# A two-layer vision transformer on one core: the later stages' weights are loaded and split in pieces during routing

## The chip, the core and the metric

The kernel runs on one core of one Trainium2 chip. The metric is the device time of one execution, in microseconds.

## The reference, cut to what matters

64 images of 196 patches and a class token (197 rows of 192 features) go through a patch embedding and two layers. Each layer is attention and a feed-forward, each added to its input and followed by a layernorm. The first feed-forward sends each token to one of four experts.

```python
h = _L0_tok_ref(x, ...)                                  # patches @ W.T + b, class token, + pos_embed
h = _layernorm(h + _L0_attn_ref(h, ...), axis=-1)        # 12 heads of 16
h = _layernorm(h + _L0_ffn_ref(h, ...), axis=-1)         # argmax of h @ Wg + bg picks 1 of 4 experts
h = _layernorm(h + _L1_attn_ref(h, sc_token, ...), axis=-1)
h = _layernorm(h + _L1_ffn_ref(h, ...), axis=-1)         # dense feed-forward + 3 small experts, top 2
```

All is float32 in the reference. The kernel multiplies in float16 pairs: a weight `w` is kept as `hi = float16(w)` and `lo = float16(w - hi)`, and a product is a sum of passes over the halves.

## The kernel before, in words

`vit_tower` runs six stages one after the other, each in a block of its own: all five engines meet at a barrier between two blocks. They are `setup`, `attention` of layer 0, `route`, `expert_ffn`, `attention` of layer 1 and `ffn`.

**Weights.** The helper `halves` in `vit_tower` allocates the tiles `hi` and `lo` of a weight and puts its load in one of two lists: `loads`, or `later` where `late` is true. `single` and `two_rows` put theirs in `loads`. Before the change `later` has two entries, the first feed-forward's `w1_0` (6144 columns) and `w2_0` (4608).

**`setup`.** SyncE first loads the float32 tables straight to their tiles (L83 to L87). Each float16 entry of `loads` goes into one of three stage buffers (L91); ScalarE converts it to `hi` (L109, L112), VectorE subtracts to get `lo` (L120). The load of entry n waits until the subtraction of entry n - 3 is done. The order before is: attention 0 (3456 columns, `lo` for 2304), `bv0` (192), attention 1 (3456), embedding (1152), `w1_1` (2304), `w2_1` (1152), `wg1` (96), `wup` (192). Two small stores fill the padding rows of `h` (L97), and VectorE adds two tables (L124).

**`attention` of layer 0.** The order of work per image is written out by hand in `ORDER`. SyncE loads the patches (`a_patch`, L358), ScalarE converts them (`a_ph`, L596), GpSimd subtracts (`a_pl`, L784), TensorE multiplies by the embedding. At the end of an image VectorE makes the layernorm's statistics, GpSimd scales twice (L821), and SyncE stores the two tiles of `h` (L371, L372). Beside this, ScalarE issues the loads of `later` before its first image (L555), converts both entries behind its last image (L631), and VectorE subtracts them behind its own last (L723).

**`route`.** 33 chunks of 384 tokens (12,672 rows, the last ones padding). Chunk n is loaded by SyncE into one of six buffers `rt_xtok` with two DMAs (L1283, L1284), as soon as the three scatters of chunk n - 6 have landed. TensorE transposes it (L1304), ScalarE copies both halves (L1343), TensorE makes the gate product (L1314), VectorE picks the expert (L1364 to L1373), TensorE ranks the tokens (L1324 to L1330), VectorE writes their places (L1379 to L1385), and GpSimd scatters the rows to their places in `grouped` with three indirect DMAs (L1426). In its step t TensorE does the transposes of chunk t + 2, the gate product of t + 1 and the rank of t; VectorE does the gate of t + 1 and the rank of t. Behind the last chunk VectorE makes the table of the experts' slots, and SyncE clears the ends of the regions (L1289).

Of the kernel before, what the change touches and what calls it, by code (L numbers as in the profile page):

```python
# [4 lines left out]
F32 = mybir.dt.float32  # L5
# [3 lines left out]
ALU = mybir.AluOpType  # L9
# [3 lines left out]
P = 128  # L13
E = 192
# [136 lines left out]
def attention(nc, layer, NB, src_d, dst_d, W, masks, ident, ident16, later, places, order, sem, sb, pb):  # L151
# [43 lines left out]
    later_raw = [sb(n_(f"later{n}"), [P, x[3]], F32) for n, x in enumerate(later)]  # L195
# [107 lines left out]
    weights_in, later_hi = sem(n_("weights_in")), sem(n_("later_hi"))  # L303
# [46 lines left out]
    with nc.Block() as block:  # L350
# [202 lines left out]
        def _(act):  # L553
            for raw, (src, hi_, lo_, size, rows) in zip(later_raw, later):
                act.dma_start(raw[:, :], src).then_inc(weights_in, 16)  # L555

# [71 lines left out]
            if later:  # L628
                act.wait_ge(weights_in, 16 * len(later))
            for raw, (src, hi_, lo_, size, rows) in zip(later_raw, later):  # L630
                nc.scalar.activation(hi_, raw[:, :], ACT.Copy).then_inc(later_hi, 1)  # L631

        @block.vector
        def _(dve):
# [86 lines left out]
            for n, (raw, (src, hi_, lo_, size, rows)) in enumerate(zip(later_raw, later)):  # L721
                dve.wait_ge(later_hi, n + 1)
                nc.vector.tensor_tensor(lo_, raw[:, :], hi_, ALU.subtract)  # L723
# [494 lines left out]
def route(nc, NC, src_d, sorted_d, place_d, W, ident, rc_d, tri_d, ones_d, table, places, sem, sb, pb):  # L1218
# [3 lines left out]
    RING = 6  # L1222
    rc = sb(n_("rc"), [P, NEXP + 2 * SLOTS_X], F32)
# [39 lines left out]
    const_in = sem(n_("const_in"))  # L1263
    C_REG, C_STEP, C_SLOT = slice(0, NEXP), slice(NEXP, NEXP + SLOTS_X), slice(NEXP + SLOTS_X, NEXP + 2 * SLOTS_X)
# [6 lines left out]
    with nc.Block() as block:  # L1271

        @block.sync
        def _(sp):
            sp.dma_start(rc[:, :], rc_d).then_inc(const_in, 16)
            sp.dma_start(tri[:, :], tri_d).then_inc(const_in, 16)
            sp.dma_start(ones[:, :], ones_d).then_inc(const_in, 16)
            for t in steps:
                n = t + 2
                if n < NC:  # L1280
                    i = n % RING
                    wait(sp, scattered[i], 16 * CT * (n // RING))
                    sp.dma_start(xtok[i][:, :, 0:E], view(src_d, n)).then_inc(loaded[i], 16)  # L1283
                    sp.dma_start(xtok[i][:, :, E:256], view(src_d, n)[:, :, EA:E]).then_inc(loaded[i], 16)  # L1284
            sp.wait_ge(table_ready, 1)
            for e in range(NEXP):
                end = sp.value_load(table[0:1, 2, e:e + 1], min_val=0, max_val=NEXP * REGION - 4 * CHUNK)
                for c in range(CT if e < NEXP - 1 else 4 * CT):
                    sp.dma_start(sorted_d[bass.ds(end + c * P, P), :], zero[:, :].bitcast(I32)).then_inc(cleared, 16)  # L1289
            sp.wait_ge(turned, 3)  # L1290
            sp.dma_start(place_d[:, :].rearrange("(c p) o -> c (p o)", p=P), place_t[0:NC * CT, :]).then_inc(kept, 16)
            sp.wait_ge(kept, 16)
            sp.wait_ge(cleared, 16 * (NEXP + 3) * CT)
# [42 lines left out]
        @block.scalar  # L1336
        def _(act):
            for n in range(NC):
                for a in range(2):
                    act.wait_ge(xT_done, 2 * n + a + 1)  # L1340
                    if a == 0:
                        wait(act, gate_done, n - 1)
                    nc.scalar.activation(xT[n % 2][:, a, :], X[a][:, :], ACT.Copy).then_inc(xT_ready, 1)  # L1343

        @block.vector
        def _(dve):
# [11 lines left out]
            for t in steps:  # L1358
# [16 lines left out]
                if t >= 0:  # L1375
# [12 lines left out]
                    dve.wait_ge(place_ready, t + 1)  # L1388

# [314 lines left out]
def vit_tower(nc, NB, a, out):  # L1704
# [7 lines left out]
    with ExitStack() as whole:  # L1712
# [31 lines left out]
        for n in range(2):  # L1744
            w = {}
            w["wh"], w["wl"] = halves(f"attn{n}", a[f"wattn{n}"], [P, 3, 2 * NG * P + 2 * E], lo_tiles=2)
            w["bqk"] = single(f"bqk{n}", a[f"bqk{n}"], [P, 2 * NG])
            if n == 0:
                w["bv2"] = two_rows("bv0", a["bv0"], [P, 1, E])
            w["bo"] = single(f"bo{n}", a[f"bo{n}"], [P, E])  # L1750
            wa.append(w)
# [7 lines left out]
        for n, ne in ((0, NEXP), (1, 1)):  # L1759
            w = {}  # L1760
            w["w1h"], w["w1l"] = halves(f"w1_{n}", a[f"w1_{n}"], [P, 2 + n, ne * KD * P], late=n == 0, lo_tiles=2)
            w["w2h"], w["w2l"] = halves(f"w2_{n}", a[f"w2_{n}"], [P, ne * KD, E], late=n == 0)
            w["b1"] = single(f"b1_{n}", a[f"b1_{n}"], [P, ne * KD])
            w["b2"] = single(f"b2_{n}", a[f"b2_{n}"], [P, ne, E])
            if n == 0:
                w["wg"] = single("wg0", a["wg0"], [P, 2, NEXP])
            else:
                w["wgh"], w["wgl"] = halves("wg1", a["wg1"], [P, 3, 32], lo_tiles=2)
# [16 lines left out]
        phase(lambda sem, sb, pb: attention(nc, 0, NB, None, scratch[0], wa[0], masks, ident, ident16, later, None,  # L1785
                                            ORDER[0], sem, sb, pb), clear=True)
        phase(lambda sem, sb, pb: route(nc, NC, scratch[0], grouped[0], place_d, wf[0], ident, a["rc"],
# [3 lines left out]
        phase(lambda sem, sb, pb: attention(nc, 1, NB, grouped[1], scratch[1], wa[1], masks, ident, ident16, [], places,  # L1791
# [106 lines left out]
```

## Time and profile before

| what | value |
|---|---|
| median of three runs | 3482.71 us (3482.55 to 3487.35) |
| the profiled execution's own time | 3481.77 us |
| its span, first to last instruction | 3480.0 us |
| TensorE (matmul) busy | 3027.6 us, 87% |
| VectorE busy | 2419.6 us, 70% |
| ScalarE busy | 2165.3 us, 62% |
| GpSimd busy | 1762.7 us, 51% |
| mean granted TensorE clock | 0.933 of 2.4 GHz |
| DMA, mean | 47 GB/s |

The span is what one profiled execution shows between its first and its last instruction; its own time is that of the same execution as the runs are timed. Busy shares are averages over six stages, each of which has a limit of its own. Everywhere below, PE is TensorE, PEld its weight loads, DVE VectorE, ACT ScalarE, POOL GpSimd, SP SyncE, and SPq or ACTq a DMA issue on that engine's queue; L123 is line 123 of the kernel before.

### The profile page before, as it was taken

The page shows a single profiled execution, that of the slowest core. Times are in us where ns is not written, and L with a number is a line of the kernel's source. Part 1 is how long each engine was busy: PE and PEld are TensorE (multiplying, and loading weights), DVE is VectorE, ACT ScalarE, POOL GpSimd, SP SyncE. Part 2 cuts the span into 40 slices and gives each one's busy share as a digit, 9 for nine tenths or more (in the row PEclk, how much of TensorE's full clock was granted, in tenths as well). Part 3 has the DMA queues.
Part 4 walks back from the last instruction along what each step waited for, and adds up shares of the span by engine and source line. Part 5 has one row for each costly group of instructions (what it writes and reads, how often), then busy time and mean ns, then how long its engine had stood idle before and what let it go on. Part 6 is the DMA issues. An engine that isn't in the chain of part 4 may idle for free. (4 is left out here: it accounts for less than half of the span.)

```text
span 3480.0 us, 117897 instructions
## 1 busy us (share of the span) xinstructions
PE 3027.6 (87%) x42770; PEld 2283.9 (66%) x42771; DVE 2419.6 (70%) x5797; ACT 2165.3 (62%) x3872; POOL 1762.7 (51%) x2405
## 2 busy tenths in 40 slices
PE   3999999999996969999588888888888888688887
PEld 2777777777775947777366666666666666466666
DVE  3777777777773446666477777777777777466666
ACT  3777777777763246666266666666666666566665
POOL 1666666666665722222355555555555555445454
PEclk9999999999995579999699999999999999899999
DMA  5111111111113632222000000000000000011111
GB/s 184 41 48 52 49 47 52 49 47 52 51 32 102 189 89 70 71 71 69 17 19 16 20 16 16 16 20 16 16 16 20 17 16 17 23 41 41 47 41 44
DMA packets 168169, 162.15 MB, mean 47 GB/s; under 512 B 57422, under 2 KB 152497, under 8 KB 167441
## 3 DMA queue, kind: packets, MB, share of 16 engines
q1 hardware_dynamic: 140174, 129.41, 12.6%
q0 software_dynamic: 14992, 25.98, 2.4%
q10 hardware_dynamic: 12915, 5.56, 0.6%
q8 instruction: 59, 0.97, 0.1%
q14 instruction: 29, 0.24, 0.0%
HBM read 101.78 MB, written 59.13 MB: 46 GB/s over the span
## 5 line engine op out<-in xcount | busy, mean ns | idle before, releaser
L684 DVE TENSOR_REDUCE a_nmax<-a_F 69x2 f16<-69x786 f32 (+3 forms) x1152 | 1104.5, 979 | 353.0 <-PE a_F L487 201.3
L588 ACT ACTIVATE a_p<-a_S 128x788 f32<-128x788 f32 (+2 forms) x1152 | 884.8, 821 | 243.6 <-PE a_S L443 235.9
L397 PE MATMUL a_F<-a_xs,sb_attn_hi 128*128 128x197 f16 x2313 | 420.9, 266 | 12.0 <-DVE a_nmax L684 5.0
L748 POOL TENSOR_TENSOR a_settle<-a_settle 1x1 f32<-1x1 f32 x577 | 105.5, 183 | 637.2 <-DVE a_otok L698 255.0
L458 PE MATMUL a_F<-a_p,a_v 128*32 128x197 f32 (+1 forms) x6144 | 359.7, 350 | 0.2 <-DVE a_xtok L651 0.2
L397 PE MATMUL a_F<-a_xs,sb_attn_lo 128*128 128x197 f16 x1542 | 355.0, 265 | 0.0
L487 PE MATMUL a_F<-a_kq 32*128 32x197 f16 (+1 forms) x1536 | 210.7, 269 | 92.8 <-DVE a_nmax L684 62.0
L397 PEld LDWEIGHTS a_F<-a_xs,sb_attn_hi 128*128 128x128 f16 x2313 | 234.5, 103 | 67.2 <-issue 30.2
L821 POOL TENSOR_SCALAR a_h<-a_r,a_mv,a_rstd 128x192 f32<-128x192 f32 (+1 forms) x256 | 266.5, 1042 | 0.1
L809 POOL TENSOR_TENSOR a_xres<-a_xtok,sb_bo 128x384 f32<-128x384 f32 x128 | 128.4, 1003 | 246.5 <-DVE a_r L705 246.5
L487 PEld LDWEIGHTS a_F<-a_kq 32*128 32x128 f16 (+1 forms) x1536 | 82.1, 99 | 254.3 <-DVE a_nmax L684 134.2
L506 PE MATMUL a_F<-sb_wtok_hi,a_ph 128*69 128x192 f16 (+1 forms) x768 | 192.8, 251 | 60.0 <-POOL a_pl L784 48.5
L567 ACT ACTIVATE a_kq<-a_F,sb_masks 128x394 f16<-128x394 f32 (+1 forms) x128 | 64.8, 506 | 278.3 <-PE a_F L397 278.3
L458 PEld LDWEIGHTS a_F<-a_p,a_v 128*32 128x32 f32 (+1 forms) x6144 | 171.1, 114 | 98.2 <-issue 24.3
L443 PE MATMUL a_S<-a_kq 32*128 32x197 f16 (+1 forms) x6144 | 227.3, 254 | 2.9 <-ACT a_p L588 2.8
L1635 DVE TENSOR_TENSOR x_hl<-x_hid,x_hh 128x384 f16<-128x384 f32 x216 | 122.4, 567 | 134.4 <-ACT x_hh L1599 130.5
L1131 DVE TENSOR_TENSOR f_hl<-f_hid,f_hh 128x384 f16<-128x384 f32 x198 | 119.6, 604 | 118.9 <-ACT f_hh L1044 115.4
L487 PE MATMUL a_F<-a_kqs,a_kq 32*128 32x196 f16 (+1 forms) x1536 | 200.2, 255 | 0.0
L1696 POOL TENSOR_TENSOR x_rstd<-x_ve,x_mhalf 128x3 f32<-128x3 f32 x36 | 40.3, 1120 | 304.0 <-DVE x_ve L1664 304.0
L1595 ACT ACTIVATE x_hid<-x_U,sb_b 128x384 f32<-128x384 f32 x216 | 125.6, 581 | 106.2 <-PE x_U L1528 94.7
L506 PE MATMUL a_F<-sb_wtok_hi,a_pl 128*69 128x192 f16 (+1 forms) x768 | 190.8, 248 | 0.0
L506 PE MATMUL a_F<-sb_wtok_lo,a_ph 128*69 128x192 f16 (+1 forms) x768 | 190.7, 248 | 0.0
(245 smaller groups left out, 8718.4 us busy)
## 6 DMA issues: line engine op xcount, KB each, us to landing
a_patch<-xp SPq DMA_DIRECT2D x64, 591.0 KB, 3.8
x_xtok<-grouped SPq DMA_DIRECT2D x36, 384.0 KB, 3.3
h<-a_h SPq DMA_DIRECT2D x128, 96.0 KB
grouped<-x_h SPq DMA_DIRECT2D x36, 288.0 KB, 2.3
rt_xtok<-h SPq DMA_DIRECT2D x33, 288.0 KB, 3.1
f_xtok<-h SPq DMA_DIRECT2D x33, 288.0 KB, 3.0
out<-f_h SPq DMA_DIRECT2D x33, 288.0 KB, 2.4
h<-a_h SPq DMA_DIRECT2D x128, 51.8 KB
```

What stands on the lines that cost most here:

```text
L397: ins = nc.tensor.matmul(out, l, rr, start=n == 0, stop=n == len(pairs) - 1, skip_group_check=True)
L443: ins = nc.tensor.matmul(S[0:m, h, kt * NT:kt * NT + NT], ks, part(kq[k], queries, heads_of(h), g, 0, NT), start=kt == 0 and keys == K1, s ...
L458: ins = nc.tensor.matmul(out[32 * h:32 * h + 32, 0:NT], v[0:m, kt, HG * g + h, :], probs[(k * U + g * BG + b) % SETS][kt][0:m, h, :], star ...
L487: ins = nc.tensor.matmul(out[:, hh, 0:NT] if own else out[:, hh, NT:NKEYS], part(kq[k], Q1, heads_of(h), which, t0, m), keys(h, which) if ...
L506: ins = nc.tensor.matmul(out[0:m, 0:E], x[:, kk, t0:t0 + m], w[:, kk, :], start=kk == 0 and third == 0, stop=kk == KD - 1 and third == 2)
L588: ins = nc.scalar.activation(probs[(k * U + idx) % SETS][kt][0:m, :, :], S[0:m, :, kt * NT:kt * NT + NT], ACT.Exp, scale=scale)
L684: ins = nc.vector.tensor_reduce(out=dst, in_=src, op=ALU.max, axis=AX.X, negate=True)
L809: ins = pool.tensor_tensor(xres[k][:, :, :], xtok[k][:, :, 0:E], W["bo"][:, :].unsqueeze(1).broadcast_to([P, 2, E]), ALU.add)
L821: ins = pool.tensor_scalar(hout[k][0:m, tt, :], r[0:m, tt, :], mv[0:m, tt, 0:1], rstd[0:m, tt:tt + 1], ALU.subtract, ALU.mult)
L1131: nc.vector.tensor_tensor(hl[n % 3][:, :], hid[n % 2][:, :], hh[n % 3][:, :], ALU.subtract).then_inc(hl_ready, 1)
L1595: nc.scalar.activation(hid[n % 2][:, :], U[n % 2][:, :], ACT.Gelu, bias=W["b1"][:, bass.ds(e * KD + n, 1)]).then_inc(gelu_done, 1)
L1635: nc.vector.tensor_tensor(hl[n % 3][:, :], hid[n % 2][:, :], hh[n % 3][:, :], ALU.subtract).then_inc(hl_ready, 1)
```

## The change

Five weights more are `late`: attention 1 and the second feed-forward's three; with `w1_0` and `w2_0` that makes six entries of `later`, 17,760 columns. They are taken out of `setup` and out of the first attention and go to `route`. There each is cut into pieces of at most 768 columns, 25 in all, and there are four buffers `raw` of 768 columns. SyncE issues piece p behind the token load of chunk p, once the conversion and the subtraction of piece p - 4 are done; ScalarE converts it behind the copies of chunk p + 1; VectorE subtracts it behind the rank work of chunk p. Three pieces have no `lo` half.

```diff
 def attention(...):
-            for raw, (src, hi_, lo_, size, rows) in zip(later_raw, later):
-                act.dma_start(raw[:, :], src).then_inc(weights_in, 16)
...
-            if later:
-                act.wait_ge(weights_in, 16 * len(later))
-            for raw, (src, hi_, lo_, size, rows) in zip(later_raw, later):
-                nc.scalar.activation(hi_, raw[:, :], ACT.Copy).then_inc(later_hi, 1)
...
-            for n, (raw, (src, hi_, lo_, size, rows)) in enumerate(zip(later_raw, later)):
-                dve.wait_ge(later_hi, n + 1)
-                nc.vector.tensor_tensor(lo_, raw[:, :], hi_, ALU.subtract)
...
 def route(...):
+    WRING, WCOLS = 4, 768
+    pieces = []
+    for src, hi, lo, size, _ in weights:
+        for c in range(0, size, WCOLS):
+            m, most = min(WCOLS, size - c), lo.shape[1]
+            pieces.append((src[:, c:c + m], hi[:, c:c + m], lo[:, c:min(c + m, most)] if c < most else None, m))
+    raw = [sb(n_(f"raw{i}"), [P, WCOLS], F32) for i in range(WRING)]
+    with_lo = lambda p: sum(x[2] is not None for x in pieces[:max(0, p)])
...
                     sp.dma_start(xtok[i][:, :, E:256], view(src_d, n)[:, :, EA:E]).then_inc(loaded[i], 16)
+                p = t + 2
+                if p < len(pieces):
+                    wait(sp, weight_hi, p - WRING + 1)
+                    wait(sp, weight_lo, with_lo(p - WRING + 1))
+                    sp.dma_start(raw[p % WRING][:, 0:pieces[p][3]], pieces[p][0]).then_inc(raw_in[p % WRING], 16)
...
                     nc.scalar.activation(xT[n % 2][:, a, :], X[a][:, :], ACT.Copy).then_inc(xT_ready, 1)
+                p = n - 1
+                if 0 <= p < len(pieces):
+                    act.wait_ge(raw_in[p % WRING], 16 * (p // WRING + 1))
+                    nc.scalar.activation(pieces[p][1], raw[p % WRING][:, 0:pieces[p][3]], ACT.Copy).then_inc(weight_hi, 1)
...
                     dve.wait_ge(place_ready, t + 1)
+                    if t < len(pieces) and pieces[t][2] is not None:
+                        dve.wait_ge(weight_hi, t + 1)
+                        m = pieces[t][2].shape[1]
+                        nc.vector.tensor_tensor(pieces[t][2], raw[t % WRING][:, 0:m], pieces[t][1][:, 0:m],
+                                                ALU.subtract).then_inc(weight_lo, 1)
...
 def vit_tower(...):
-            w["wh"], w["wl"] = halves(f"attn{n}", a[f"wattn{n}"], [P, 3, 2 * NG * P + 2 * E], lo_tiles=2)
+            w["wh"], w["wl"] = halves(f"attn{n}", a[f"wattn{n}"], [P, 3, 2 * NG * P + 2 * E], late=n == 1,
+                                          lo_tiles=2)
...
-            w["w1h"], w["w1l"] = halves(f"w1_{n}", a[f"w1_{n}"], [P, 2 + n, ne * KD * P], late=n == 0, lo_tiles=2)
-            w["w2h"], w["w2l"] = halves(f"w2_{n}", a[f"w2_{n}"], [P, ne * KD, E], late=n == 0)
+            w["w1h"], w["w1l"] = halves(f"w1_{n}", a[f"w1_{n}"], [P, 2 + n, ne * KD * P], late=True, lo_tiles=2)
+            w["w2h"], w["w2l"] = halves(f"w2_{n}", a[f"w2_{n}"], [P, ne * KD, E], late=True)
...
-                w["wgh"], w["wgl"] = halves("wg1", a["wg1"], [P, 3, 32], lo_tiles=2)
+                w["wgh"], w["wgl"] = halves("wg1", a["wg1"], [P, 3, 32], late=True, lo_tiles=2)
```

How the rows of an engine stand is told at three places. The first is SyncE in setup, behind its float32 loads; `stage` is a stage buffer, `wattn` the attention weights, `w_1` the second feed-forward's. Before:

```order
L91 DMA stage<-wattn 128x3456
L91 DMA stage<-bv 128x192
L91 DMA stage<-wattn 128x3456
L91 DMA stage<-wtok 128x1152
L91 DMA stage<-w_1 128x2304
L91 DMA stage<-w_1 128x1152
L91 DMA stage<-wg 128x96
L91 DMA stage<-wup 128x192
L97 DMA h<-pos 64x192 x2
```

Now:

```order
L91 DMA stage<-wattn 128x3456
L91 DMA stage<-bv 128x192
L91 DMA stage<-wtok 128x1152
L91 DMA stage<-wup 128x192
L97 DMA h<-pos 64x192 x2
```

Four loads are gone, and `wup` moved from the eighth place to the fourth, the first that waits for a stage buffer.

The second is SyncE at the head of routing, where `rt_xtok` is a token buffer and `h` the tokens. Before:

```order
L1277 DMA rt_ones<-ones 128x128
L1283 DMA rt_xtok<-h 128x3x192
L1284 DMA rt_xtok<-h 128x3x64
L1283 DMA rt_xtok<-h 128x3x192
L1284 DMA rt_xtok<-h 128x3x64
L1283 DMA rt_xtok<-h 128x3x192
L1284 DMA rt_xtok<-h 128x3x64
```

Now, with `rt_raw` a buffer for a piece:

```order
L1276 DMA rt_ones<-ones 128x128
L1282 DMA rt_xtok<-h 128x3x192
L1283 DMA rt_xtok<-h 128x3x64
L1288 DMA rt_raw<-wattn 128x768
L1282 DMA rt_xtok<-h 128x3x192
L1283 DMA rt_xtok<-h 128x3x64
L1288 DMA rt_raw<-wattn 128x768
```

A piece stands behind each chunk's two token loads, and the next chunk's loads stand behind the piece and its waits.

The third is VectorE in a step of routing. Now:

```order
L1387 TENSOR_TENSOR rt_at<-rt_R,rt_base 128x12
L1389 TENSOR_TENSOR rt_at<-rt_at,rt_chosen 128x12
L1390 TENSOR_TENSOR rt_base<-rt_base,rt_R 128x4
L1393 TENSOR_REDUCE rt_place<-rt_at 128x3
L1400 TENSOR_TENSOR sb_attn_lo<-rt_raw,sb_attn_hi 128x768
L1372 TENSOR_TENSOR rt_lg<-rt_G,sb_bg 128x12
L1375 TENSOR_REDUCE rt_top<-rt_lg 128x3
```

The subtraction of a piece stands between a chunk's places and the gate of the next but one; before, the row of the places is followed by that of the gate.

## Rows read from the trace of the kernel before

**Rows 1.** The page: span, and busy time, share and instructions of each engine.
```profile
span 3480.0 us, 117897 instructions
PE 3027.6 (87%) x42770; PEld 2283.9 (66%) x42771; DVE 2419.6 (70%) x5797; ACT 2165.3 (62%) x3872; POOL 1762.7 (51%) x2405
```

**Rows 2.** Timeline of setup: start, duration in us, engine, line, instruction [idle before <- releaser].
```profile
18.42 2.56 DVE L120 TENSOR_TENSOR sb_attn_lo<-stage,sb_attn_hi 128x2304 f16<-128x2304 f32 x1 [18.42 <-ACT sb_attn_hi L112]
...
21.01 0.33 SPq L91 DMA_DIRECT2D stage<-wtok  x1
...
26.32 1.36 DVE L120 TENSOR_TENSOR sb_wtok_lo<-stage,sb_wtok_hi 128x1152 f16<-128x1152 f32 x1 [0.97 <-ACT sb_wtok_hi L112]
...
31.84 0.33 SPq L91 DMA_DIRECT2D stage<-wup  x1
32.21 1.29 SPq L97 DMA_DIRECT2D h<-pos  x2
...
33.77 0.45 ACT L109 ACTIVATE sb_wup<-stage,sb_masks 128x192 f16<-128x192 f32 x1 [1.88 <-DMA stage<-wup]
...
35.47 30.89 SPq L358 DMA_DIRECT2D a_patch<-xp  x4
35.47 0.09 POOL L727 MEMSET a_settle<- 1x5 f32 x1 [34.99 <-POOLq L79]
```

**Rows 3.** The patches: the first's conversion, weights' issue (timeline), and landing times (tile).
```profile
35.48 0.89 ACTq L555 DMA_DIRECT2D a_later<-w  x2
...
44.12 1.19 ACT L596 ACTIVATE a_ph<-a_patch 128x1182 f16<-128x1182 f32 x1 [9.89 <-DMA a_patch<-xp]
...
DMA to landing us min/median/max: 3.6/3.8/15.8
```

**Rows 4.** Timeline of the first attention's end, with the previous image's scaling.
```profile
1053.73 1.99 POOL L821 TENSOR_SCALAR a_h<-a_r,a_mv,a_rstd 128x192 f32<-128x192 f32 x2
...
1058.72 9.25 ACT L631 ACTIVATE sb_w_hi<-a_later 128x6144 f16<-128x6144 f32 x2
...
1063.57 12.72 POOL L821 TENSOR_SCALAR a_h<-a_r,a_mv,a_rstd 128x192 f32<-128x192 f32 x2
1064.06 11.43 DVE L723 TENSOR_TENSOR sb_w_lo<-a_later,sb_w_hi 128x6144 f16<-128x6144 f32 x2 [1.55 <-ACT sb_w_hi L631]
1076.31 0.35 SPq L371 DMA_DIRECT2D h<-a_h  x1
...
1079.93 0.36 SPq L1275 DMA_DIRECT2D rt_rc<-rc  x1
```

**Rows 5.** Windows: start:end, length, PE, PEld, DVE, ACT, POOL busy (count), PEclk, DMA share, GB/s.
```profile
1079.93:1243.03 163.10, 131.51 (x793) 129.78 (x793) 59.71 (x381) 32.41 (x66) 95.91 (x103) 0.50 0.58 178
...
1099.00:1205.00 106.00, 103.07 (x626) 102.22 (x625) 43.96 (x288) 25.53 (x52) 75.13 (x79) 0.50 0.63 191
10.00:15.00 5.00, 0.00 (x0) 0.00 (x0) 0.00 (x0) 0.31 (x1) 0.00 (x0) 1.00 0.98 400
```

**Rows 6.** Waits of PE in routing: who waited for whom, us, times, longest.
```profile
PE rt_X L1304 <- DMA rt_xtok<-h: 27.8, 9, 23.8
```

**Rows 7.** Timeline of routing's last chunks.
```profile
1205.60 0.96 POOL L1426 DMA_INDIRECT grouped<-rt_xtok,rt_place  x1 [0.30 <-issue]
...
1208.91 0.37 SPq L1283 DMA_DIRECT2D rt_xtok<-h  x1
...
1212.52 1.52 PE L1304 MATMUL rt_X<-sb_ident,rt_xtok 128*128 128x128 f32 x6
1212.64 0.17 DVE L1364 TENSOR_TENSOR rt_lg<-rt_G,sb_bg 128x12 f32<-128x12 f32 x1 [2.06 <-PE rt_G L1314]
...
1214.42 0.16 DVE L1385 TENSOR_REDUCE rt_place<-rt_at 128x3 uint32<-128x12 f32 x1
...
1222.60 0.96 POOL L1426 DMA_INDIRECT grouped<-rt_xtok,rt_place  x1 [0.30 <-DVE rt_place L1385]
1222.83 0.31 DVE L1395 TENSOR_TENSOR rt_over<-rt_count,rt_rc 128x144 f32<-128x144 f32 x1
```

**Rows 8.** Tile rt_xtok: scatters (duration ns min/median/max), and the landing of its loads.
```profile
L1426 POOL DMA_INDIRECT grouped<-rt_xtok,rt_place x99: 954/960/1231, 1097.1 to 1228.9; - x99
...
DMA to landing us min/median/max: 2.4/3.0/4.5
```

More of the change, by code:

```diff
@@ L148, with attention @@
 }
-def attention(nc, layer, NB, src_d, dst_d, W, masks, ident, ident16, later, places, order, sem, sb, pb):
+def attention(nc, layer, NB, src_d, dst_d, W, masks, ident, ident16, places, order, sem, sb, pb):
     L0 = layer == 0
@@ L194, in attention @@
     place = None if L0 else [sb(n_(f"place{i}"), [P, 2], U32) for i in range(2)]
-    later_raw = [sb(n_(f"later{n}"), [P, x[3]], F32) for n, x in enumerate(later)]
     if not L0:
@@ L1215, in _, with route @@
             run(pool, body)
-def route(nc, NC, src_d, sorted_d, place_d, W, ident, rc_d, tri_d, ones_d, table, places, sem, sb, pb):
+def route(nc, NC, src_d, sorted_d, place_d, W, weights, ident, rc_d, tri_d, ones_d, table, places, sem, sb, pb):
     n_ = lambda s: f"rt_{s}"
     RING = 6
+    WRING, WCOLS = 4, 768
[4 more added lines that the diff above has]
+            pieces.append((src[:, c:c + m], hi[:, c:c + m], lo[:, c:min(c + m, most)] if c < most else None, m))
+    assert len(pieces) < NC
+    raw = [sb(n_(f"raw{i}"), [P, WCOLS], F32) for i in range(WRING)]
+    with_lo = lambda p: sum(x[2] is not None for x in pieces[:max(0, p)])
     rc = sb(n_("rc"), [P, NEXP + 2 * SLOTS_X], F32)
@@ L1263, in route @@
     const_in = sem(n_("const_in"))
+    raw_in = [sem(n_(f"raw_in{i}")) for i in range(WRING)]
+    weight_hi, weight_lo = sem(n_("weight_hi")), sem(n_("weight_lo"))
     C_REG, C_STEP, C_SLOT = slice(0, NEXP), slice(NEXP, NEXP + SLOTS_X), slice(NEXP + SLOTS_X, NEXP + 2 * SLOTS_X)
@@ L1784, in vit_tower @@
                                         (pos, tokb, wa[0]["addend"]), scratch, a["pos"], NB * NT))
-        phase(lambda sem, sb, pb: attention(nc, 0, NB, None, scratch[0], wa[0], masks, ident, ident16, later, None,
+        phase(lambda sem, sb, pb: attention(nc, 0, NB, None, scratch[0], wa[0], masks, ident, ident16, None,
                                             ORDER[0], sem, sb, pb), clear=True)
-        phase(lambda sem, sb, pb: route(nc, NC, scratch[0], grouped[0], place_d, wf[0], ident, a["rc"],
+        phase(lambda sem, sb, pb: route(nc, NC, scratch[0], grouped[0], place_d, wf[0], later, ident, a["rc"],
                                         a["tri"], a["ones"], table, places, sem, sb, pb))
@@ L1790, in vit_tower @@
                                              ident, sem, sb, pb))
-        phase(lambda sem, sb, pb: attention(nc, 1, NB, grouped[1], scratch[1], wa[1], masks, ident, ident16, [], places,
+        phase(lambda sem, sb, pb: attention(nc, 1, NB, grouped[1], scratch[1], wa[1], masks, ident, ident16, places,
                                             ORDER[1], sem, sb, pb))
```

1 line of the change is left out of this document (removed).

## The prediction

> **What bounds the kernel now.** I read the page first, then the windows of the stages, then the timeline at the two ends of the first attention and inside routing. The whole program spans 3480.0 us, with TensorE busy 87% of it [rows 1]; the six stages run one after the other with a barrier between them, so what an edit is worth is read where its stage ends, and an edit in one stage shifts all that follows. Setup is 0 to 35.47 us: TensorE has no work there, and the stage ends with whatever weight is split last [rows 2]. The first attention is 35.47 to 1079.93. Its end is two GpSimd instructions, their store and the store's landing [rows 4]. Routing is 1079.93 to 1243.03, with the granted clock at 0.50, that is 1.2 GHz, from its first to its last window [rows 5]. In the steady part, 1099 to 1205 us, TensorE runs 626 instructions; a chunk has 24 (6 transposes, 12 gate products, 6 rank products), so that is 26.1 chunks at 4.06 us, of which TensorE is busy 103.07/26.1 = 3.95. It is nearly the bound, but not alone: apart from the 23.8 us before its first transpose it waits 4.0 us in 8 places for token loads [rows 6]. Those loads wait on a ring of six buffers: chunk 26's third scatter is issued at 1205.60, SyncE starts chunk 32's load at 1208.91, and its transposes start at 1212.52, almost as the load lands [rows 7]. So two loops have the same period here, TensorE's 3.95 and the ring's, and a delay d in the ring's loop costs about d/6 per chunk.
>
> **Setup loses 10.8 us.** Gone are the loads, conversions and subtractions of the second attention's weights, of the second feed-forward's two matrices and of its router. The stage ring has three buffers, so the embedding weight, third in the new order, is issued at once instead of at 21.01, and lands under the first weight's work. The only load left that waits is `wup`: it waits for the first subtraction, which ends at 18.42 + 2.56 = 20.98, and so is issued at 21.01, where the embedding weight's load was. From its issue to its conversion takes 33.77 - 31.84 = 1.93, and from there to the next stage 35.47 - 33.77 = 1.70 [rows 2]. New end: 21.01 + 1.93 + 1.70 = 24.64, so 10.8 us less. Next late: the two pad stores behind it take 1.29 + about 2 us to land, from 21.4 that is 24.7, a tie; VectorE's embedding split (1.36) is over by 22.7. The first weight may land up to 1 us earlier, as less stands beside it. Bounds 10.3 to 11.8.
>
> **The first attention starts 4.3 us sooner.** Its first patch is issued at 35.47 [rows 2] and lands so late that the conversion starts at 44.12, 8.65 us after, because 5.5 MB of weights are issued on ScalarE's queue at the same moment; over the 64 patches the landing is 3.6 / 3.8 / 15.8 us at least, in the median and at most [rows 3]. With the weights gone I take 4.3, since the second patch still follows 0.4 us behind the first. Bounds for the gain 8.65 - 5.1 = 3.5 and 8.65 - 3.6 = 5.0. All else in the prologue is a chain behind this conversion.
>
> **The first attention ends 10.7 us sooner.** At its end VectorE's two subtractions (11.43) run beside GpSimd's two last scalings of `h`, and these take 12.72 instead of the 1.99 that the same pair took at 1053.73 [rows 4]. ScalarE's conversions (9.25) go too, but they were not on the path. Without them the pair ends at 1063.57 + 1.99 = 1065.56, the store goes out 0.02 later as now, and the next stage starts 3.62 after it, at 1069.2 instead of 1079.93. Bounds 10.2 and 11.0.
>
> The Trainium skill (SBUF — State Buffer, section "SBUF: two separate sides") says that a VectorE instruction with two SBUF inputs and a GpSimd instruction that reads SBUF lock each other out for a whole instruction. The trace agrees, by the 12.72 above.
>
> **Routing takes 25 pieces.** They are 5 + 8 + 6 + 3 + 2 + 1 pieces of at most 768 columns, one a chunk, done by chunk 24 of 33. Each adds:
> - ScalarE: one conversion. 10752 columns take 9.25 us [rows 4], so 768 take 0.66 and a fixed part, under 0.95. ScalarE works 25.53/26.1 = 0.98 us a chunk [rows 5]: hidden, if the piece has landed, and it was issued about 3 chunks ahead.
> - VectorE, in 22 of them: one subtraction, 0.96 us (1.36 for 1152 columns, 2.56 for 2304 [rows 2]). It stands behind the rank work, where VectorE then waits 2.06 us for the next gate product [rows 7]: hidden with 1 us left.
> - SyncE: one issue, about 0.4 us (0.33 to 0.37 for one [rows 2, 7]), with waits for the conversion and subtraction of the piece four back. Behind this wait stands the next token load. Place 29 is written at 1214.42; the subtraction behind it would end near 1215.6 and the piece be issued by 1216.1. The ring would release the load behind it at 1208.91 + 2 x 3.95 = 1216.8 [rows 7]. So the new wait ends first, by 0.7 us: nothing.
> - the DMA engines: 393 KB. At 400 GB/s and a share of 0.98 that is 0.96 us of all sixteen. They are busy 0.63 x 4.06 = 2.6 us a chunk [rows 5], so 3.5 of 4.06 afterwards: not a bound, but the token load now often has a piece just ahead of it in the same queue, and the scatters share the engines. I take 0.5 us on the load and 0.3 on the scatter; together 0.8/6 = 0.13 per chunk, 3.3 us over 25. Bounds: nothing, and 0.96 on each, 0.32 per chunk or 8.0 us.
>
> At the head, the load of chunk 1 now goes out 0.4 us later, behind piece 0 (up to 0.96). It was already waited for, so the delay shifts everything: +1.4, bounds 0.4 and 2.0. Routing in all: +4.7, bounds +0.4 to +10.
>
> **Sum.** -10.8 - 4.3 - 10.7 + 3.3 + 1.4 = -21.1. The profiled execution took 3481.77 us (0.9 below the median of the three runs, 3482.71), so 3460.7. A measurement of this kernel can tell about 0.2%, 7 us, from no change.
>
> **The rivals.**
> - *GpSimd is locked out (0.17).* The piece's subtraction has two SBUF inputs and starts just when GpSimd takes the place and issues its scatters. GpSimd needs 3 x (0.96 + 0.30) = 3.8 us a chunk; with 0.96 of blocking it needs 4.74, 0.68 over 4.06, in 22 chunks 15.0 us; it would be the bound and hide the ring's 3.3. Time: 3481.8 - 25.8 + 1.4 + 15.0 = 3472.4. For it: the pair at the attention's end. Against it: the scatter issued at 1222.60 takes its 0.96 while VectorE's comparison of two SBUF tiles runs inside it at 1222.83, unslowed [rows 7], and of 99 scatters the shortest, median and longest take 954, 960 and 1231 ns [rows 8], the longest being the first. The skill's rule on that port, read as covering the scatter's read of its index, gives this rival's 3472.
> - *Routing pays almost nothing (0.10).* The pieces fill the DMA engines' gaps. Time 3481.8 - 25.8 + 0.4 = 3456.4, or 3454 with the upper bounds of the savings.
> - *Token loads queue behind pieces (0.04), slower than before.* A patch did land 15.8 us after its issue, when weights were queued [rows 3]; loads land in 3.0, at most 4.5 [rows 8]. With 12 us more in the ring's loop, 2.0 per chunk, 50 us: 3507. It decides from 7.5 us in the loop: (25.8 - 1.4 + 7)/25 = 1.26 per chunk. Against it: that queue held 5.5 MB, here it is 0.39 at a time, and total load stays under the period.
> - *The attention's end does not shorten (0.02)*: another instruction is late there. Time 3460.7 + 10.7 = 3471.4. Against it: behind 1063.57 the timeline has only this pair and the work that goes [rows 4].
>
> **How the numbers follow.** The forecast has 0.67. Range 3452 to 3475: down to the cheap rival with the savings at their upper bounds, up over the lock-out. Faster by over 0.2% (below 3474.8): the forecast, the cheap rival, the short ending and seven tenths of the lock-out, with some doubt kept back, 0.88. Within 0.2%: 0.08. Slower: 0.04.
>
> **What would show it.** Right: the first patch issued at 24 to 25 us and converted 4 to 4.6 later; GpSimd's last pair of the attention at 2.0; routing 165 to 171 us long instead of 163.1, with a chunk at 4.1 to 4.3; scatters still 960 ns; SyncE's waits in routing mostly for scatters. Wrong: scatters of over 1.2 us behind a subtraction or gaps of over 0.5 between them (the lock-out); ScalarE or VectorE waiting for pieces; token loads landing after 5 us. If the clock in routing leaves 1.2 GHz, my 3.95 is not TensorE's time any more.

## The result and the profile after

The change takes the median from 3486.39 us (3482.55 to 3487.35) to 3469.90 us (3467.32 to 3476.07), six runs each; three of the six before are those of the table ahead. The medians differ by 16.5 us. The ratio, 0.9956 with a 95% interval of 0.9944 to 0.9967, is taken over all the runs and stands for 15.3 us less, between 11.5 and 19.5. The profiled execution took 3467.32 us with a span of 3465.5, which is 14.5 less than the span before [rows 1]. The forecast was 21.1 less, so the time foretold was 6.6 us too low by the spans; the measured time is inside the range. On both sides of routing the time moved as foretold; inside routing it did not.

**Setup and the first patch.** Timeline of the changed kernel (columns as in [rows 2]):

```profile
20.68 0.33 SPq L91 DMA_DIRECT2D stage<-wup  x1
...
22.51 0.45 ACT L109 ACTIVATE sb_wup<-stage,sb_masks 128x192 f16<-128x192 f32 x1 [3.05 <-DMA stage<-wup]
...
24.30 0.81 SPq L356 DMA_DIRECT2D a_patch<-xp  x2
...
28.21 1.19 ACT L591 ACTIVATE a_ph<-a_patch 128x1182 f16<-128x1182 f32 x1 [5.25 <-DMA a_patch<-xp]
```

`wup` goes out at 20.68 and is converted 1.83 later, and the first patch is issued at 24.30 instead of 35.47 [rows 2]: 11.17 off. It is converted 3.91 us after its issue, where it had been 8.65 [rows 3]: 4.74 off.

**The end of the first attention** (timeline of the changed kernel):

```profile
1048.35 2.00 POOL L809 TENSOR_SCALAR a_h<-a_r,a_mv,a_rstd 128x192 f32<-128x192 f32 x2
1050.37 0.34 SPq L369 DMA_DIRECT2D h<-a_h  x1
...
1054.10 0.35 SPq L1274 DMA_DIRECT2D rt_rc<-rc  x1
```

GpSimd's last pair takes 2.00 instead of 12.72 [rows 4], and routing starts 3.73 behind the store. It starts at 1054.10 instead of 1079.93: 25.83 saved up to here, against 25.8 foretold.

**Routing** then gives 9.98 of it back: its windows are the whole stage, its steady part, and sixty us of that for comparison with the experiments (columns as in [rows 5]):

```profile
1054.10:1227.18 173.08, 131.87 (x793) 129.91 (x793) 79.64 (x403) 49.48 (x91) 103.72 (x103) 0.50 0.73 220
1073.00:1165.00 92.00, 80.40 (x486) 79.47 (x486) 50.88 (x239) 33.94 (x60) 66.04 (x62) 0.50 0.87 255
1100.00:1160.00 60.00, 52.24 (x319) 51.48 (x319) 34.63 (x158) 22.27 (x39) 43.22 (x41) 0.50 0.89 262
```

The stage is 173.08 us instead of 163.10. In 92 us TensorE runs 486 instructions, 20.25 chunks at 4.54 us instead of 4.06, and is busy 80.40/20.25 = 3.97 of each, as before. So it waits more; its work has not grown. The changed kernel's waits of PE in routing, as in [rows 6], then those of SP (L39 is a helper that waits for a semaphore), then the tile `rt_xtok`, as in [rows 8]:

```profile
PE rt_X L1308 <- DMA rt_xtok<-h: 27.5, 15, 13.2
```

```profile
SPq L1282 <- DMA grouped<-rt_xtok,rt_place: 51.9, 24, 4.4
SPq L39 <- DVE sb_w_lo L1400: 29.4, 15, 4.4
```

```profile
L1439 POOL DMA_INDIRECT grouped<-rt_xtok,rt_place x99: 957/963/1838, 1072.3 to 1213.8; - x99
...
DMA to landing us min/median/max: 2.4/4.3/5.5
```

Leaving out the first wait, TensorE waits 14.3 us for token loads instead of 4.0 [rows 6]. The landing times of this view, 4.3 us instead of 3.0 [rows 8], pool token loads and scatters; by themselves the loads land in 4.3 instead of 3.1, and the scatters, from their issue, in 4.0 instead of 2.6 (medians of those whose landing the profile tells, 22 of 66 loads and 15 of 99 scatters in the changed kernel). The median scatter's issue is as short as before, but the longest now takes 1.84, and the mean is 1041 ns against 962 (99 scatters in 103.1 and 95.3 us). Two places of the timeline show how they lengthen:

```profile
1094.32 0.16 DVE L1393 TENSOR_REDUCE rt_place<-rt_at 128x3 uint32<-128x12 f32 x1
...
1094.57 0.96 DVE L1400 TENSOR_TENSOR sb_w_lo<-rt_raw,sb_w_hi 128x768 f16<-128x768 f32 x1
1094.76 1.61 POOL L1439 DMA_INDIRECT grouped<-rt_xtok,rt_place  x1 [0.36 <-DVE rt_place L1393]
...
1101.74 0.96 POOL L1439 DMA_INDIRECT grouped<-rt_xtok,rt_place  x1 [0.30 <-issue]
...
1102.30 0.96 DVE L1400 TENSOR_TENSOR sb_w_lo<-rt_raw,sb_w_hi 128x768 f16<-128x768 f32 x1
1103.01 1.09 POOL L1439 DMA_INDIRECT grouped<-rt_xtok,rt_place  x1 [0.30 <-issue]
```

VectorE writes the places, goes straight on to the piece's subtraction, and GpSimd's first scatter, started 0.19 us into it, ends 0.84 after it. In the second place the scatter at 1101.74 was already running when the subtraction started, and takes its 0.96; the next one starts 0.71 into the subtraction and takes 1.09, so that it ends 0.84 after it too. So the length of a scatter understates the hold. 19 of the 99 scatters start inside a subtraction; the very first ends 1.10 us after the subtraction's end, all others 0.83 to 0.88. In a chunk with a subtraction the third scatter therefore ends 4.42 us after the places instead of 3.77 (medians).

The later stages differ by 1.3 us in the sum, and between all the runs told of here the `expert_ffn` stage alone, untouched in each, lies between 412.1 and 417.1 us. So the experiments are read by routing's own length (163.1 before, 173.1 after) and by the time from the start of the first transpose to that of the last, called the **chunk span** (the gaps below and the 1.1 us within the last chunk): 129.1 before, 139.7 after, so 10.6 more. Each chunk span is that of one profiled execution, and a difference of 1 to 2 us between two of them isn't told from chance (experiment 6 shows why). The medians are given too, but 2 or 3 us can't be told by them. One execution of experiment 10 was in a slower state, at 3538.67 us, and is left out of its ratio.

Between those transposes, the gaps from chunk to chunk (worked out from the starts of the first transposes of each chunk in the timeline) are, for the kernel before and after:

```
before  2.62 3.75 3.89 3.89 3.90 3.89 3.89 4.12 4.32 4.50 4.05 3.92 3.89 3.90 4.31 3.92
        3.89 4.03 3.91 3.96 4.68 4.29 3.91 3.90 3.89 4.37 4.73 3.91 3.89 3.94 3.99 3.91
after   3.62 3.76 3.89 3.89 4.96 5.75 3.91 3.90 3.89 5.87 4.81 3.91 3.90 4.55 5.84 3.91
        3.90 4.20 5.75 4.49 3.92 4.42 5.44 3.96 3.91 3.89 3.90 3.89 4.29 3.92 4.35 3.97
```

3.89 is TensorE's own pace. The extra comes in lumps with every fifth or fourth chunk: the ring of six buffers falls behind and TensorE waits for a load. The head (the first gap) costs 1.0 of the 10.6.

### The profile page after: what moved, and what is told of

Read it like the earlier page. It is cut to its first block and busy times, and to the rows that moved or that the text cites. A ratio compares the mean times of both kernels' runs of the same rounds, so it can differ in the third digit from the quotient of the medians.

```text
span 3465.5 us, 117972 instructions
## 1 busy us (share of the span) xinstructions
PE 3027.3 (87%) x42770; PEld 2282.7 (66%) x42771; DVE 2422.3 (70%) x5813; ACT 2166.8 (63%) x3891; POOL 1763.0 (51%) x2405
## 5 line engine op out<-in xcount | busy, mean ns | idle before, releaser
L809 POOL TENSOR_SCALAR a_h<-a_r,a_mv,a_rstd 128x192 f32<-128x192 f32 (+1 forms) x256 | 256.4, 1002 | 0.1
```

What stands on the lines that cost most here:

```text
L809: ins = pool.tensor_scalar(hout[k][0:m, tt, :], r[0:m, tt, :], mv[0:m, tt, 0:1], rstd[0:m, tt:tt + 1], ALU.subtract, ALU.mult)
```

## The experiments

The theory at the start was that the pieces' loads cost most of the ten us, by lengthening the loop through the six token buffers. The rivals were the lock-out of GpSimd by the pieces' subtractions, and SyncE's waits for piece buffers, behind which token loads stand.

**1. No lock-out.** The low halves are made by ScalarE with one input.

```diff
                     nc.scalar.activation(pieces[p][1], raw[p % WRING][:, 0:pieces[p][3]], ACT.Copy).then_inc(weight_hi, 1)
+                    if pieces[p][2] is not None:
+                        m = pieces[p][2].shape[1]
+                        nc.scalar.activation(pieces[p][2], raw[p % WRING][:, 0:m], ACT.Copy).then_inc(weight_lo, 1)
...
-                    if t < len(pieces) and pieces[t][2] is not None:
-                        dve.wait_ge(weight_hi, t + 1)
-                        m = pieces[t][2].shape[1]
-                        nc.vector.tensor_tensor(pieces[t][2], raw[t % WRING][:, 0:m], pieces[t][1][:, 0:m],
-                                                ALU.subtract).then_inc(weight_lo, 1)
```

> In routing each piece's low half is written by ScalarE with a second copy of the raw piece instead of VectorE's subtraction, so the low halves are wrong in value and right in size. The loads and all waits stay. Routing took 173.1 us in the changed kernel and 163.1 before. If the 10 us are the lock-out (subtractions with two SBUF inputs that hold scatters back), scatters are all near 0.96 us again and routing falls to 163 to 165. If they are the token loads that land later beside the pieces (4.3 us in the median instead of 3.0), scatters are short again and routing stays at 170 to 172. If both count, 167 to 169.

Its scatters (tile `rt_xtok`):

```profile
L1437 POOL DMA_INDIRECT grouped<-rt_xtok,rt_place x99: 954/960/1230, 1071.0 to 1209.6; - x99
```

No scatter is long any more, so the subtraction was what held them. The chunk span is 136.5, 3.2 less than after; routing takes 170.5, as was expected for the loads alone. The median is 3469.35, ratio 0.9961 (0.9947 to 0.9975), which can't tell 3 us. The hold is real, and its price is the smaller part. What is gone is the hold and not VectorE's time: in the changed kernel VectorE waits another 0.81 us or more for the next gate product behind every subtraction.

**2. No piece loads**, conversions and subtractions kept.

```diff
-                p = t + 2
-                if p < len(pieces):
-                    wait(sp, weight_hi, p - WRING + 1)
-                    wait(sp, weight_lo, with_lo(p - WRING + 1))
-                    sp.dma_start(raw[p % WRING][:, 0:pieces[p][3]], pieces[p][0]).then_inc(raw_in[p % WRING], 16)
...
+            for r in raw:
+                pool.memset(r[:, :], 0.0).then_inc(raw_in[0], 1)
...
-                    act.wait_ge(raw_in[p % WRING], 16 * (p // WRING + 1))
+                    act.wait_ge(raw_in[0], WRING)
```

> The 25 loads of pieces are left out; the four buffers are zeroed once, and conversions and subtractions run as in the changed kernel, so the weights are zero. Only ScalarE's and VectorE's work stays in routing. If the 10 us are the lock-out, routing stays at 171 to 173 and there are some 16 scatters of 1.1 to 1.8 us; if they are the loads or SyncE's new waits, token loads land in 3.0 us again and routing is 163 to 165. If both count, 166 to 169.

The chunk span is 131.4, 8.3 less; routing takes 165.3, the median is 3459.58, ratio 0.9927 (0.9910 to 0.9944). The long scatters stay (up to 1838 ns), and in its window TensorE has most of its share back:

```profile
1100.00:1160.00 60.00, 57.26 (x347) 56.82 (x346) 37.34 (x172) 24.86 (x44) 45.24 (x44) 0.50 0.63 191
```

57.26 busy and a DMA share of 0.63, where the changed kernel has 52.24 and 0.89. The loads are the larger part. SyncE's waits and issues for the pieces went with them; experiments 3 and 7 take these apart.

**3. Eight piece buffers** instead of four, so that SyncE doesn't wait for a conversion or subtraction.

```diff
-    WRING, WCOLS = 4, 768
+    WRING, WCOLS = 8, 768
```

> Eight buffers for pieces instead of four, so SyncE's waits for conversions and subtractions are over long before. If SyncE's wait in front of the next token load makes part of the 10 us, routing gets shorter by 2 us or more (171 or less); if it ends before the ring of token buffers would release the load anyway, as the prediction has it, routing stays within 1 us of 173.

Its waits for subtractions are gone from the list and become waits for scatters (90.3 us instead of 51.9). The chunk span is 138.3, routing 171.6, the median 3466.09, ratio 0.9948 (0.9931 to 0.9965). The new wait costs 1.3 by these two chunk spans, which is within what two profiles differ by; it is small here, with six token buffers. Experiment 11 shows that it isn't with eight.

**4. Eight token buffers** in the changed kernel, and **5.** the same in the kernel before.

```diff
 def route(...):
-    RING = 6
+    RING = 8
```

> Eight token buffers in routing instead of six, all else as in the changed kernel. If the ring's loop is the bound (4.54 us times 6 = 27.2 us, over 8 that is 3.4), the chunk goes back to TensorE's own 3.95 or 4.0 and routing to 161 to 164. If GpSimd is the bound because of the lock-out (3.8 + 0.65 = 4.45 us a chunk), routing stays at 170 to 173. If the DMA engines are the bound (share 0.87 now), it stays there too and the share rises above 0.9.

> The kernel before with eight token buffers in routing instead of six. If the ring's loop takes part in setting routing's 4.06 us a chunk (TensorE's own is 3.95), routing falls from 163.1 by some 3 to 4 us, to 159 to 160, and the waits for token loads inside it go from 4.0 us to near nothing. If TensorE alone sets it, it stays at 163.

In the changed kernel the chunk span falls to 131.2 and routing to 164.6, just above the 161 to 164 expected, though the DMA engines are busier than ever (the window of 4, then that of 5):

```profile
1100.00:1160.00 60.00, 56.90 (x344) 56.30 (x343) 36.05 (x168) 24.49 (x44) 45.79 (x43) 0.50 0.93 276
```

```profile
1100.00:1160.00 60.00, 60.00 (x369) 60.00 (x369) 25.70 (x169) 15.20 (x31) 44.57 (x47) 0.50 0.64 199
```

In these 60 us the transfers are as slow as in the changed kernel (medians: token loads land in 4.4 against 4.3, scatters in 4.5 against 4.7) and 8.5 us are back: what costs is not a late transfer as such, but that it is late in a loop of six. In the kernel before, the two buffers more make TensorE busy in all of the 60 us, with a chunk span of 123.9, 5.2 less, and routing takes 157.8 where 159 to 160 was expected: there the ring already cost 5. The medians are 3463.97, ratio 0.9946 (0.9930 to 0.9963), and 3475.77, ratio 0.9985 (0.9976 to 0.9994). In 4 SyncE now stands at the subtractions instead, 46.1 us in 16 waits and 12.7 in 3.

**6. Neither loads nor lock-out**, the diffs of 1 and 2 together, timed once. It asks if the two parts add up.

> Both left out: no loads of pieces, and the low half written by ScalarE instead of VectorE's subtraction. Left in routing are 47 ScalarE copies. If the two causes are all there is, routing is 162 to 164, as in the kernel before (163.1). If ScalarE's conversions cost something by themselves, or the code of more instructions does, 165 or more.

The chunk span is 127.5, routing 161.4, the time 3453.45. From 2 to this, the lock-out costs 3.9; from 1 to this, the loads cost 9.0; from after to 2 and to 1 it was 8.3 and 3.2. They add up within a microsecond, and ScalarE's copies by themselves cost nothing that can be seen. 127.5 is even 1.6 under the kernel before, which does less; of this 0.5 is the first gap, 2.08 where that one's is 2.62, and the rest is not explained. So two profiles can differ by this much for no reason known here.

**7. Pieces on ScalarE's queue**, eight piece buffers. Is it that a token load stands behind a piece in the same queue?

```diff
-    WRING, WCOLS = 4, 768
+    WRING, WCOLS = 8, 768
...
-                p = t + 2
-                if p < len(pieces):
-                    wait(sp, weight_hi, p - WRING + 1)
-                    wait(sp, weight_lo, with_lo(p - WRING + 1))
-                    sp.dma_start(raw[p % WRING][:, 0:pieces[p][3]], pieces[p][0]).then_inc(raw_in[p % WRING], 16)
...
+                p = n + 2
+                for p in (range(3) if n == 0 else (n + 2,)):
+                    if p < len(pieces):
+                        wait(act, weight_hi, p - WRING + 1)
+                        wait(act, weight_lo, with_lo(p - WRING + 1))
+                        act.dma_start(raw[p % WRING][:, 0:pieces[p][3]], pieces[p][0]).then_inc(raw_in[p % WRING], 16)
```

> The pieces' loads are issued by ScalarE instead of SyncE, with eight piece buffers (so to be held against the run with eight piece buffers on SyncE: routing 171.6, loads landing in 3.5 to 3.7 us). If token loads are late because a piece stands just ahead in the same queue, they land in 3.0 to 3.2 again and routing falls to 165 to 168. If they are late because all queues share the sixteen DMA engines, landing and routing stay (170 to 173).

The chunk span is 137.7 against 138.3 in experiment 3, routing 171.0 against 171.7; the median is 3466.64, ratio 0.9963 (0.9950 to 0.9976). In the sum the queue makes no difference. At the head it does: with no piece ahead of chunk 1's load the first gap is 2.05 instead of 3.72, and the later gaps give most of it back. In the Trainium skill (DMA: Bandwidth & Descriptors, section "Issuing engines are not separate DMA queues") transfers started by different engines run on the same sixteen engines and interleave. By that rule this run should come out as experiment 3 but for the head, and it does, within 0.6 us in all. It also says how the pieces reach the scatters, which are issued by GpSimd: they share the engines.

**8. Fourteen pieces**: the weights of the second attention and of the second feed-forward, its router's with them, are split in setup again.

```diff
-            w["wh"], w["wl"] = halves(f"attn{n}", a[f"wattn{n}"], [P, 3, 2 * NG * P + 2 * E], late=n == 1,
+            w["wh"], w["wl"] = halves(f"attn{n}", a[f"wattn{n}"], [P, 3, 2 * NG * P + 2 * E],
...
-            w["w1h"], w["w1l"] = halves(f"w1_{n}", a[f"w1_{n}"], [P, 2 + n, ne * KD * P], late=True, lo_tiles=2)
-            w["w2h"], w["w2l"] = halves(f"w2_{n}", a[f"w2_{n}"], [P, ne * KD, E], late=True)
+            w["w1h"], w["w1l"] = halves(f"w1_{n}", a[f"w1_{n}"], [P, 2 + n, ne * KD * P], late=n == 0, lo_tiles=2)
+            w["w2h"], w["w2l"] = halves(f"w2_{n}", a[f"w2_{n}"], [P, ne * KD, E], late=n == 0)
...
-                w["wgh"], w["wgl"] = halves("wg1", a["wg1"], [P, 3, 32], late=True, lo_tiles=2)
+                w["wgh"], w["wgl"] = halves("wg1", a["wg1"], [P, 3, 32], lo_tiles=2)
```

> One part of the change alone: only the first feed-forward's two weights (14 pieces) go to routing, the second attention's and second feed-forward's are back in setup. Setup should be 35.5 us again, the first attention should keep its earlier start and its short end (15.5 us less in all), and routing should cost about 14/25 of the 10 us, 5 to 6. Total about 3472, 3 us over the changed kernel. If the cost of routing does not go with the number of pieces, it is 8 or more above the changed kernel or below it.

The two ends came as foretold: setup ends at 35.01, the first patch is converted 4.06 later, and routing starts 16.2 us earlier than in the kernel before (15.5 expected). Routing takes 171.2, 8.1 more than before for 14 pieces, where in proportion to the pieces it had been 5.6 (10 x 14/25). That was a miss. The median is 3476.86, ratio 0.9977 (0.9967 to 0.9988). The gaps show where:

```
        3.52 3.76 3.89 3.90 5.92 4.80 3.91 4.51 5.46 5.43 3.91 4.47 4.94 5.14 3.91 3.90
        3.89 3.89 3.89 4.43 4.99 3.91 3.89 3.90 3.89 4.44 3.91 3.89 3.89 4.41 3.91 4.03
```

What goes beyond 3.89 in each, summed over the third to the sixteenth gap, is 9.6 here, 8.5 in the changed kernel and 1.9 in the kernel before; over the last sixteen it is 2.9, 6.0 and 3.0. So in the changed kernel too the early pieces cost more than the late ones: 6.6 of 9.6, though nine of the last sixteen gaps still have a piece beside them. Fourteen of 25 pieces would be 5.4 of the 9.6, so this explains 1.2 us, about half of the miss. Why the same chunks cost 7.7 in this kernel and 6.6 in the changed one is open.

**9. Both rings at eight, and no lock-out by another way**: the piece is copied to PSUM by ScalarE, and VectorE subtracts from there.

```diff
-    RING = 6
+    RING = 8
...
-    WRING, WCOLS = 4, 768
+    WRING, WCOLS = 8, 768
...
+    rawp = pb(n_("rawp"), [P, 1024], F32)
...
+                    if pieces[p][2] is not None:
+                        m = pieces[p][2].shape[1]
+                        wait(act, weight_lo, with_lo(p))
+                        for c in range(0, m, 512):
+                            k = min(512, m - c)
+                            ins = nc.scalar.activation(rawp[:, c:c + k], raw[p % WRING][:, c:c + k], ACT.Copy)
+                        ins.then_inc(weight_ps, 1)
...
+                        dve.wait_ge(weight_ps, with_lo(t + 1))
...
-                        nc.vector.tensor_tensor(pieces[t][2], raw[t % WRING][:, 0:m], pieces[t][1][:, 0:m],
-                                                ALU.subtract).then_inc(weight_lo, 1)
+                        for c in range(0, m, 512):
+                            k = min(512, m - c)
+                            ins = nc.vector.tensor_tensor(pieces[t][2][:, c:c + k], rawp[:, c:c + k],
+                                                          pieces[t][1][:, c:c + k], ALU.subtract)
+                        ins.then_inc(weight_lo, 1)
```

> The changed kernel with eight token buffers, eight piece buffers, and the subtraction's raw operand in PSUM (ScalarE copies it there, one copy more per piece), so VectorE has one SBUF input. If the routing cost is the ring's loop, made longer by late loads and by held scatters, routing falls to 159 to 162, all scatters are near 0.96 us, and the total is 3452 to 3456. If the DMA engines or ScalarE's added 0.8 us a chunk set a bound of their own, routing stays at 164 or more, as with eight token buffers alone (164.7).

It missed: chunk span 131.3, routing 165.6, median 3458.90, ratio 0.9935 (0.9923 to 0.9947). The scatters are short again (at most 1230 ns), but ScalarE now waits for the one buffer in PSUM, and TensorE's transposed chunk stands behind it (waits of ACT in routing):

```profile
ACT rt_rawp L1359 <- DVE sb_w_lo L1412: 36.4, 17, 4.6
```

**10. The same, with the copy to PSUM two steps later**, when the subtraction of the piece before is long done:

```diff
+                p = n - 3
+                if 0 <= p < len(pieces):
                     if pieces[p][2] is not None:
                         m = pieces[p][2].shape[1]
                         wait(act, weight_lo, with_lo(p))
```

**11. The changed kernel with both rings at eight**, and the lock-out left in:

```diff
-    WRING, WCOLS = 4, 768
+    WRING, WCOLS = 8, 768
...
-    RING = 6
+    RING = 8
```

> As the run with PSUM operand and deep rings, but ScalarE copies piece p to PSUM behind chunk p + 3 instead of p + 1, when the one PSUM tile is free. If ScalarE's 42 us of waits for that tile, which held back the transposes' copies, were what kept routing at 165.6, it falls to 158 to 161 and the total to 3450 to 3453. If a DMA share of 0.9 is a bound by itself, it stays at 164 or more.

> The changed kernel with eight token buffers and eight piece buffers and nothing else. The lock-out stays. Between eight token buffers alone (routing 164.7, with 59 us of SyncE's waits for subtractions) and the kernel before with eight (157.8): if SyncE's waits for subtractions still cost something there, 160 to 163; if not, 164 to 165.

The window of 11 and its scatters:

```profile
1100.00:1160.00 60.00, 60.00 (x369) 60.00 (x369) 39.95 (x182) 25.81 (x47) 45.99 (x47) 0.50 0.89 279
```

```profile
L1439 POOL DMA_INDIRECT grouped<-rt_xtok,rt_place x99: 956/960/1839, 1073.3 to 1200.4; - x99
```

In both TensorE is busy in all of the 60 us and every gap from the third on is 3.89 or 3.90. The chunk spans are 125.2 and 125.1, routing 158.4 and 158.5; for 11 that is below both ranges expected (160 to 163, 164 to 165). The medians are 3450.09, ratio 0.9902 (0.9887 to 0.9917), and 3453.43, ratio 0.9909 (0.9894 to 0.9924): both are faster than either kernel, and not told apart. All 25 pieces are loaded, the DMA share is 0.87 and 0.89, in 11 scatters are still held (up to 1.84 us, mean 990 ns), and behind the head none of it costs anything. At the head 1.2 us are left: the first gap is 3.41 in 11 and 2.23 in experiment 5. Contention and lock-out were prices of the ring's loop. And SyncE's wait for piece buffers, worth 1.3 with six token buffers, is worth 6.1 with eight: that is what the chunk span falls by from experiment 4 to 11, where only the piece buffers differ.

## Why the prediction was right in sign, and too low by 6.6 us

- **Setup, -10.8**: -11.17, inside the bounds. `wup` was issued as the first subtraction ended, as said, and that subtraction ended 0.32 earlier. What ended the stage is a tie, as said too: the next stage starts 1.96 behind the end of the pad stores' issue (1.97 before), and 0.35 behind VectorE's last instruction (0.26 before).
- **Head of the attention, -4.3**: -4.74, inside the bounds. The patch was converted 3.91 after its issue, just before the "4 to 4.6" told.
- **End of the attention, -10.7**: the pair at 2.00 and the rest of the sum, 25.83 - 11.17 - 4.74 = 9.92. It holds the loss of 10.72 in the pair, less 0.8 in the 64 images and the last store, and is 0.3 under the lower bound. The three together missed by 0.03, and that is luck: their errors cancelled.
- **Routing, +4.7**: +9.98, at the end of the bounds (+0.4 to +10) and above the 165 to 171 us and 4.1 to 4.3 a chunk told. Here the prediction failed, in two terms, the DMA engines' and the lock-out. The head's term, +1.4, measured 1.0 in the first gap.
- **The term for the DMA engines, 3.3 us** of "0.5 us on the load and 0.3 on the scatter", was mis-sized. By experiments 2 and 6 the loads cost 8.3 to 9.0, of which 1.3 to 2.0 is the first gap, so 6.3 to 7.8 in the ring. That is near the upper bound of 8.0. The parts of the loop, in us, medians over the chunks that have a piece beside them, worked out from starts and ends in the timelines:

| part of the ring's loop | before | after |
|---|---|---|
| end of the third scatter's issue to SyncE's next load | 2.42 | 3.04 |
| issue of a load to its transposes, where TensorE waited for it | 3.97 | 4.79 |
| transposes to places | 13.92 | 14.48 |
| places to the end of the third scatter's issue | 3.77 | 4.42 |

- Together they are 2.65 longer; a sixth of that is 0.44 a chunk, and 4.54 - 4.06 = 0.48 was seen. So the form, a sixth per chunk, was about right. The transfers are 1.44 longer where 0.8 was taken. 0.65 is the held scatter, taken as nothing. 0.56 lies between transposes and places, where no work was added on TensorE. In its order a chunk's transposes stand ahead of the gate and rank work of the two chunks before it, so that a wait for a load delays older chunks as well; this fits, but no run tests it alone.
- **"the scatter issued at 1222.60 takes its 0.96 while VectorE's comparison of two SBUF tiles runs inside it at 1222.83, unslowed"**, in the prediction's rivals, was read as evidence against the lock-out. It was the wrong case: there the scatter had started first. In the changed kernel too the 12 scatters that a subtraction starts inside of take 0.96, and the 19 that start inside a subtraction end some 0.84 behind it. The price of the lock-out is 3.2 to 3.9 us, not nothing. But it didn't make GpSimd the bound either, which was the rival's 15.0. The third scatter ends 0.65 later, not 0.96, and in experiment 11, with the hold left in, chunks follow each other in 3.89: there the first scatter of most chunks starts about 0.7 into the subtraction, behind the one before it, and takes only 0.13 more. The Trainium skill (SBUF — State Buffer, section "Who interferes with whom") says that a VectorE instruction with two SBUF inputs contends with a GpSimd instruction that reads SBUF. The trace agrees, if a scatter is taken as one that reads. The same section reports a probe in which such an instruction did not stall a DMA, and gives a reason for it that it marks as inferred; for the indirect scatter here the measurement says otherwise, with 1.61 instead of 0.96.
- **SyncE's new wait, "nothing"**: 40 us of waiting (29.4 for the feed-forwards' pieces, 10.4 for the second attention's), but 1.3 or less in the time (experiment 3), because the ring releases the next load at almost the same moment, as reckoned. This holds for six token buffers only (experiment 11).
- **TensorE's own 3.95 a chunk** is 3.89 by the gaps, and the ring cost 5.2 us already in the kernel before (experiment 5). That the two loops lie close together, the base of the whole reckoning, was right.
- **The rivals.** "Pays almost nothing" fell with the landings. "Token loads queue behind pieces" had the mechanism of the miss at another size: 10 us, not 50. The lock-out is half true. The median of after lies between the forecast and the lock-out's 3472.4 by coincidence: two smaller prices sum to nearly the same. The range held because it was drawn to reach past this rival, not because the routing term was right.
- **Conversion and subtraction** took the 0.83 and 0.96 reckoned and are hidden: the copies by experiment 6, the subtraction by VectorE's wait of 0.81 or more behind each.

## What to carry to other kernels

Work that is put beside a loop with a ring of buffers is priced by the ring first: sum what each transfer and each instruction in the loop gets longer under the new load, divide by the ring's depth, and add it to any period that is already near the bound. If the ring can be made deeper for memory that is there, do that before or with the move: here two token buffers and four piece buffers more turned ten lost microseconds into one, and five that the kernel had lost all along came back. Deepen both: a wait in one ring that costs nothing can stand behind a wait of the other, and comes out when that one goes (1.3 us with six token buffers, 6.1 with eight). And when a trace is used as evidence that two instructions don't hold each other up, look at which of them started first; and measure a hold by when the held instruction ends, since one that starts late in it looks hardly longer.

## What the hardware showed that was not expected

- A scatter that GpSimd issues is held by a VectorE subtraction with two SBUF inputs when it starts inside it, wherever it starts: 0.19 us into it (1094.76, 1.61 long) or 0.71 (1103.01, 1.09 long), it ends 0.84 after the subtraction's end. A scatter that is running when the subtraction starts takes its 0.96, in all 12 cases. With ScalarE doing the low halves, or with one operand in PSUM, the longest of 99 is 1.23, the first one, as before.
- Latency rises well before the sixteen DMA engines are full. In the sixty us of the windows, with the token loads' and scatters' own bytes the same, the medians are: 3.0 to 3.1 us for a load and 2.8 to 3.2 for a scatter at a share of 0.62 to 0.64 (before, experiments 5 and 6); 3.4 to 3.6 and 3.8 at 0.83 (experiments 3 and 7); 4.3 to 4.4 and 4.5 to 4.7 at 0.89 to 0.93 (after, experiment 4). Experiment 11 at 0.89 has 4.1 and 3.9. Each is of the 6 to 30 transfers in the window whose landing the profile tells.
- The granted clock of TensorE is 0.50, so 1.2 GHz, in every window of routing, also in experiments 5, 10 and 11 where it is busy in 60.00 of 60 us, mostly by float32 transposes and float32 products of four columns. No run here shows what would raise it.
